# Vision-transformer kernel on one core: queries and keys produced with features in the rows, rotated with a shuffle of neighbouring rows

## The chip, the cores and the metric

One core of one Trainium2 chip. The metric is the device time of one execution, in microseconds (us). The kernel drives five engines from hand-written queues: TensorE (PE, matrix products and transposes), VectorE (DVE), ScalarE (ACT), GpSimd (POOL) and SyncE (SP, which issues DMAs).

## What is computed

64 images of 3 x 96 x 96 are cut into patches and embedded as 37 tokens of 256 features. Then one attention block (16 heads of 16, rotary embedding, causal), one gated feed-forward block, and a mixture of 8 experts, two for each token. What the change touches is the rotary embedding:

```python
def apply_rope(x, cos, sin):            # x: batch, position, head, 16 features
    xr = x[..., 0::2]
    xi = x[..., 1::2]
    or_ = xr * c - xi * s               # c, s: by position and feature pair
    oi_ = xr * s + xi * c
    return jnp.stack([or_, oi_], axis=-1).reshape(x.shape)
...
q = (x @ wq).reshape(b, s, N_HEADS, HEAD_DIM)
k = (x @ wk).reshape(b, s, N_HEADS, HEAD_DIM)
q = apply_rope(q, cos, sin)
k = apply_rope(k, cos, sin)
scores = jnp.einsum('bqhd,bkhd->bhqk', q, k) * scale
```

## The kernel before, in words

The 64 images are worked in four groups of 16 (`GROUPS`, `GI`). A group has 592 tokens (`GT`), in five tiles of 128, 128, 128, 128 and 80 tokens (`TILES`, `NT`), or in two halves of 296 (`HALF`, 8 images). All products are float32. After a setup and a head that prepares group 0, each group passes two sections. `mix(g)` is its attention in ten steps of one pair of images each; from group 1 on, the gate products of the group before run beside it. `unit(g)` is the output product (`wo`), the transposes `a2`, the gated feed-forward (`glu`, `up`, `w2`), and, between the last of these, the first part of the next group f = g + 1. In the order written out for TensorE in `unit_jobs`:

1. `a1`: the five tiles of the normalised tokens are transposed by TensorE; ScalarE applies gain and offset into `a1T` (features in the rows, tokens in the columns), two activations a tile (line 1077).
2. `qk` (line 790): tile by tile, `a1T` is the stationary operand and the 512 columns of the query and key weights stream. The result has tokens in the rows, so a head's feature pairs are neighbouring columns.
3. `rotate` on VectorE (lines 1465 and 1467): one product with the cosines over 512 columns, two products with the signed sines over 256 columns each, which read the even columns and write the odd ones and the other way round. All three read PSUM.
4. `rotated` on GpSimd (line 1266) adds the two.
5. `qkT` (line 798): TensorE transposes the sum in four blocks, and ScalarE copies it out (lines 1096 and 1097) to `kT` and, scaled, `qT`, with features in the rows.
6. `spread_keys` on GpSimd (line 1274) copies the keys of one pair of images into `kx`, masked by head. The score product waits for it.

`qk` and `qkT` alternate with the five `w2` jobs; then come the `v` jobs, then the transposes `y` of the finished rows, then score 0 of `mix(f)`. On VectorE the rotations stand between `unit_sum` 0 to 4 (the `w2` results), which are followed by `unit_statistics` and `unit_normal`; these make the rows that `y` transposes. On GpSimd `inverse_deviation`, which `unit_normal` waits for, follows the five `rotated`. In the head the same steps stand among the transposes of group 1's pixels (`patch`, line 769), for which VectorE's `take_pixels` (line 1430) must have run.

Every TensorE job takes the next PSUM bank in a ring: eight banks in the setup, head and unit sections, six in the mix sections (the score has bank 4, with 5 beside it), and a job waits until the bank's last user has been emptied. The class `Banks` counts this out of the job lists; an `out` job with an even number skips to an even place of the ring. So another list of jobs gives later jobs other predecessors in their banks.

Of the kernel before, what the change touches and what calls it, by code (L numbers as in the profile page):

```python
# [9 lines left out]
ALU = mybir.AluOpType  # L10
# [18 lines left out]
PATCHES = 2 * PK  # L29

# [25 lines left out]
PRIMED = 16  # L56
QK_RING = 3
# [4 lines left out]
C_COS = 2 * P  # L62
C_SIN = C_COS + NT * HD
C_IOTA = C_SIN + NT * HD
# [16 lines left out]
def constants():  # L81
    c = np.zeros((P, C_ALL), np.float32)
    p = np.arange(P)
    c[:, C_ID:C_ID + P] = np.eye(P)
    c[:, C_TRI:C_TRI + P] = p[:, None] < p[None, :]
    key = np.arange(SEQ)
    c[:, C_MASK:C_MASK + SEQ] = np.where(key[None, :] <= (p % PITCH)[:, None], 0.0, NEG)
    freqs = (np.float32(1.0) / np.float32(10000.0) ** (np.arange(0, HD, 2, dtype=np.float32) / np.float32(HD))).astype(np.float32)
    for t, (a, n) in enumerate(TILES):
        ang = (((a + p) % SEQ).astype(np.float32)[:, None] * freqs[None, :]).astype(np.float32)  # L90
        c[:, C_COS + t * HD:C_COS + (t + 1) * HD] = np.repeat(np.cos(ang), 2, axis=1)
        s = np.repeat(np.sin(ang), 2, axis=1)
        s[:, 0::2] *= -1
        c[:, C_SIN + t * HD:C_SIN + (t + 1) * HD] = s
# [47 lines left out]

VALUE_BATCHES = (range(0, 2), range(2, NT))
# [3 lines left out]
def head_jobs():  # L147
    return (
        [("embed", 0, 0), ("embed", 0, 1), ("embed", 0, 2)] + each_tile("table", 0) + [("small", 0, 0), ("embed", 0, 3), ("embed", 0, 4)]
        + [("a1", 0, 0), ("a1", 0, 1), ("a1", 0, 2), ("qk", 0, 0), ("qk", 0, 1), ("qk", 0, 2), ("a1", 0, 3), ("a1", 0, 4), ("qkT", 0, 0), ("qk", 0, 3)]  # L150
        + channel(1, 0) + [("qkT", 0, 1), ("qk", 0, 4), ("qkT", 0, 2)] + channel(1, 1) + [("v", 0, 0), ("v", 0, 1), ("qkT", 0, 3)]
        + channel(1, 2) + [("v", 0, 2), ("v", 0, 3), ("qkT", 0, 4), ("v", 0, 4)]
    )
# [59 lines left out]
def unit_jobs(g):  # L213
# [25 lines left out]
    if fresh:  # L239
        yield from each_tile("a1", f)  # L240
        yield from (("qk", f, 0), ("qk", f, 1), ("qk", f, 2), ("w2", g, 0), ("qkT", f, 0), ("qk", f, 3), ("w2", g, 1), ("qkT", f, 1),
                    ("qk", f, 4), ("w2", g, 2), ("qkT", f, 2), ("qkT", f, 3), ("w2", g, 3), ("qkT", f, 4), ("w2", g, 4))
    else:
        yield from each_tile("w2", g)
# [73 lines left out]
def build(nc, x, tok_W, tok_b, cls_token, pos_enc, wq, wk, wv, wo, w1, w2, w3, ln1_g, ln1_b, ln2_g, ln2_b,  # L318
# [3 lines left out]
    with ctx:  # L322
# [46 lines left out]
        front = Area("front", 2 * XC + 2 * GRID * P + QK_RING * 2 * D + 2 * 2 * D + DM * GT + PK * D + NT * D + DM * 2 * D + DM * D)  # L369
        xin = front.cut(2 * XC).rearrange("p (b n) -> p b n", b=2)  # L370
        xp = front.cut(2 * GRID * P).rearrange("p (u w n) -> p u w n", u=2, w=GRID)
        qk = front.cut(QK_RING * 2 * D).rearrange("p (b n) -> p b n", b=QK_RING)
        swapped = front.cut(2 * 2 * D).rearrange("p (b n) -> p b n", b=2)
# [160 lines left out]
        kT_ready = sem("kT_ready")  # L534
# [92 lines left out]
        def _(sp):  # L627
# [87 lines left out]
            all_read(sp, "qkT", LAST, range(NT))  # L715
# [39 lines left out]
        def _(pe):  # L755
# [27 lines left out]
            def project(g, t):  # L783
                a, n = TILES[t]
                vacant_for(pe, "qk", g, t)
                read_of(pe, "a1", g, t)
                if g == 0 and t == 0:
                    pe.wait_ge(proj_in, 16 * 3)
                for k in range(DM):
                    mm = pe.matmul(bank("qk", g, t)[0:n, :], a1T[:, k, a:a + n], wqk_s[:, k, :], start=(k == 0), stop=(k == DM - 1))  # L790
                filled(mm, "qk", g, t)

            def turn_queries(g, t):
                n = TILES[t][1]
                vacant_for(pe, "qkT", g, t)
                pe.wait_ge(qk_ready, g * NT + t + 1)
                for m in range(2 * DM):
                    mm = pe.transpose(bank("qkT", g, t)[:, m * P:m * P + n], qk[0:n, t % QK_RING, m * P:(m + 1) * P], ident[0:n, 0:n])
                filled(mm, "qkT", g, t)
# [11 lines left out]
            def score(g, i):  # L811
# [4 lines left out]
                if i == 0:  # L816
                    all_read(pe, "qkT", g, range(NT))
# [127 lines left out]
            def do(kind, g, i):  # L945
# [18 lines left out]
                elif kind == "qkT":  # L964
                    turn_queries(g, i)
# [102 lines left out]
        def _(act):  # L1068
# [23 lines left out]
            def queries(g, t):  # L1092
                a, n = TILES[t]
                full_of(act, "qkT", g, t)
                src = bank("qkT", g, t).rearrange("p (m n) -> p m n", m=2 * DM)
                act.activation(kT[:, :, a:a + n], src[:, DM:2 * DM, 0:n], ACT.Copy).then_inc(kT_ready, 1)
                emptied(act.activation(qT[:, :, a:a + n], src[:, 0:DM, 0:n], ACT.Copy, scale=float(HD) ** -0.5), "qkT", g, t)

# [52 lines left out]
            def do(kind, g, i):  # L1151
                if kind == "patch":
                    patch(g, i)
                elif kind == "a1":
                    turned("a1", a1T, g, i, S_G1, S_B1)
                elif kind == "a2":
                    turned("a2", a2T, g, i, S_G2, S_B2)
                elif kind == "y":
                    turned("y", yT, g, i)
                elif kind == "qkT":  # L1160
                    queries(g, i)
# [76 lines left out]
        def _(pool):  # L1238
# [24 lines left out]
            def rotated(g, t):  # L1263
                n = TILES[t][1]
                read_of(pool, "qk", g, t)
                pool.tensor_tensor(qk[0:n, t % QK_RING, :], qk[0:n, t % QK_RING, :], swapped[0:n, t % 2, :], ALU.add).then_inc(qk_ready, 1)  # L1266

            def spread_keys(g, i):
                last_tile = min(NT - 1, ((i + 1) * 2 * SEQ - 1) // P)
                pool.wait_ge(kT_ready, g * NT + last_tile + 1)  # L1270
# [54 lines left out]
            for t in range(NT):  # L1325
                rotated(0, t)
            spread_keys(0, 0)
            spread_keys(0, 1)
            for g in range(GROUPS):
# [14 lines left out]
                if fresh:  # L1344
# [4 lines left out]
                    for t in range(NT):  # L1349
                        rotated(f, t)  # L1350
                inverse_deviation(1, g, 0)
                inverse_deviation(1, g, 1)
                if g < LAST:
                    spread_keys(f, 0)
                    spread_keys(f, 1)
# [34 lines left out]
        def _(dve):  # L1390
# [62 lines left out]
            def rotate(g, t):  # L1453
                n = TILES[t][1]
                full_of(dve, "qk", g, t)
                if t >= QK_RING:
                    full_of(dve, "qkT", g, t - QK_RING)
                if t >= 2:
                    dve.wait_ge(qk_ready, g * NT + t - 1)
                src = bank("qk", g, t)[0:n, :].rearrange("p (h c) -> p h c", c=HD)  # L1460
                heads = 2 * HEADS

                def angles(at):
                    return con[0:n, at + t * HD:at + (t + 1) * HD].rearrange("p (a c) -> p a c", a=1)
                dve.tensor_tensor(qk[0:n, t % QK_RING, :].rearrange("p (h c) -> p h c", c=HD), src, angles(C_COS).to_broadcast([n, heads, HD]), ALU.mult)
                for e in range(2):
                    ins = dve.tensor_tensor(swapped[0:n, t % 2, :].rearrange("p (h c) -> p h c", c=HD)[:, :, e::2], src[:, :, 1 - e::2],  # L1467
                                            angles(C_SIN)[:, :, e::2].to_broadcast([n, heads, HD // 2]), ALU.mult)
                emptied(ins, "qk", g, t)
# [215 lines left out]
            def unit(g):  # L1685
# [28 lines left out]
                if fresh:  # L1714
                    for t in range(3):
                        rotate(f, t)
                unit_sum(g, 0)
                if fresh:
                    rotate(f, 3)
                unit_sum(g, 1)  # L1720
                if fresh:
                    rotate(f, 4)
# [46 lines left out]
            rotate(0, 0)  # L1769
            rotate(0, 1)  # L1770
# [124 lines left out]
```

## Time and profile before

| | |
|---|---|
| median of 3 runs | 616.41 us (611.62 to 618.12) |
| the profiled execution | 616.27 us, of which the span from first to last instruction is 614.2 us |
| mean granted TensorE clock | 0.975 of full speed |
| PE, DVE, ACT, POOL busy | 551.7, 357.8, 225.2, 175.8 us |

The profile is one execution. "Busy" is the time in which an instruction of the engine ran; "idle before" is the gap on that engine just ahead of a row, with the instruction that ended it. The share of an engine is a mean over sections that have different limits, so the sections are read one by one.

### The profile page before, as it was taken

To read this page: it belongs to the slowest core of one execution; us is meant where nothing else is said; L and a number is where in the kernel's file an instruction comes from. 1 tells how busy PE (TensorE), PEld (TensorE's weight loads), DVE (VectorE), ACT (ScalarE), POOL (GpSimd) and SP (SyncE) were. 2 spreads that over 40 slices of the span, in tenths; PEclk is the share of its full clock that TensorE was granted. 3 is DMA by queue.
4 is the path that set the end of the run, shared out by engine and by line. 5 is a ranking of instruction groups with operands and counts; after the bars stand their busy time and mean duration, and the time that the engine had idled before them with its cause. 6 is when DMAs were issued, how large, how long until landed. Compare 5 with 4: busy or idle time off the path is not lost. (4 is left out here: it accounts for less than half of the span.)

```text
span 614.2 us, 11398 instructions
## 1 busy us (share of the span) xinstructions
PE 551.7 (90%) x4295; PEld 416.0 (68%) x4295; DVE 357.8 (58%) x965; ACT 225.2 (37%) x540; POOL 175.8 (29%) x228
## 2 busy tenths in 40 slices
PE   2898897999999989999999999999999899998590
PEld 1765675667767778767767887768678678676140
DVE  1168576664587663874677556745876646536240
ACT  2315353341474532231665332313845231540030
POOL 2036452614364112222462032033551300100113
PEclk9999999899999999999999999999999999999596
DMA  7509030020100100310200100101092029630100
GB/s 177 160 9 336 28 93 1 2 8 1 51 26 7 41 1 1 91 29 0 63 20 3 39 1 2 41 1 48 27 351 69 2 66 378 219 104 1 60 1 7
DMA packets 26063, 39.34 MB, mean 64 GB/s; under 512 B 2942, under 2 KB 21536, under 8 KB 26007
## 3 DMA queue, kind: packets, MB, share of 16 engines
q1 hardware_dynamic: 23658, 36.72, 19.2%
q0 software_dynamic: 976, 0.47, 0.8%
q10 hardware_dynamic: 1374, 1.40, 0.7%
q8 instruction: 37, 0.61, 0.4%
q14 instruction: 18, 0.15, 0.1%
HBM read 30.99 MB, written 5.59 MB: 60 GB/s over the span
## 5 line engine op out<-in xcount | busy, mean ns | idle before, releaser
L882 PE MATMUL ps<-a2T,glu_area 128*128 128x296 f32 x352 | 90.4, 418 | 2.7 <-ACT a2T L1077 2.7
L882 PEld LDWEIGHTS ps<-a2T,glu_area 128*128 128x128 f32 x352 | 67.2, 193 | 23.3 <-issue 3.7
L905 PE MATMUL ps<-a2T,gate_area 128*128 128x296 f32 x256 | 72.3, 422 | 1.9 <-ACT a2T L1074 1.9
L915 PE MATMUL ps<-gate_area,hid 128*128 128x256 f32 (+1 forms) x320 | 73.3, 384 | 0.0
L1282 POOL TENSOR_TENSOR mix<-mix,share 128x592 f32<-128x592 f32 x32 | 39.8, 1244 | 93.3 <-DVE share L1488 92.2
L915 PEld LDWEIGHTS ps<-gate_area,hid 128*128 128x128 f32 (+1 forms) x320 | 57.1, 182 | 11.3
L780 PE MATMUL ps<-front,hid 128*128 128x256 f32 (+1 forms) x240 | 56.4, 393 | 1.4 <-ACT hid L1090 0.7
L905 PEld LDWEIGHTS ps<-a2T,gate_area 128*128 128x128 f32 x256 | 45.7, 190 | 16.6 <-issue 5.4
L894 PE MATMUL ps<-glu_area,hid 128*128 128x256 f32 (+1 forms) x240 | 54.4, 379 | 0.0
L780 PEld LDWEIGHTS ps<-front,hid 128*128 128x128 f32 (+1 forms) x240 | 44.3, 188 | 11.1 <-issue 2.9
L894 PEld LDWEIGHTS ps<-glu_area,hid 128*128 128x128 f32 (+1 forms) x240 | 43.3, 182 | 11.5 <-issue 4.4
L1111 ACT ACTIVATE mix<-ps 128x512 f32<-128x512 f32 x64 | 34.9, 601 | 40.5 <-PE ps L839 40.4
L1266 POOL TENSOR_TENSOR front<-front 128x512 f32<-128x512 f32 (+1 forms) x20 | 25.8, 1292 | 83.0 <-DVE front L1467 83.0
L1274 POOL TENSOR_TENSOR mix<-mix,con 128x296 f32<-128x296 f32 x64 | 46.1, 741 | 0.0
L1549 DVE SCALAR_TENSOR_TENSOR hid<-act_area 128x296 f32<-128x296 f32 x64 | 34.9, 545 | 14.0 <-ACT act_area L1148 14.0
L1147 ACT ACTIVATE act_area<-ps,gate_exp_bias 128x296 f32<-128x296 f32 x64 | 32.5, 507 | 25.3 <-PE ps L905 24.0
L790 PE MATMUL ps<-front 128*128 128x512 f32 (+1 forms) x80 | 36.6, 596 | 3.0 <-ACT front L1077 2.5
L1133 ACT ACTIVATE act_area<-ps 128x296 f32<-128x296 f32 x40 | 16.7, 418 | 57.4 <-PE ps L882 57.4
L1486 DVE TENSOR_REDUCE total<-mix 128x16 f32<-128x592 f32 x32 | 24.6, 770 | 20.5 <-ACT mix L1106 20.1
L1517 DVE SCALAR_TENSOR_TENSOR act_area<-act_area,ps 128x296 f32<-128x296 f32 (+1 forms) x48 | 21.9, 456 | 23.9 <-PE ps L882 20.7
L839 PE MATMUL ps<-con,mix 128*128 128x128 f32 x256 | 34.1, 276 | 0.0
L1148 ACT ACTIVATE act_area<-ps,gate_lin_bias 128x296 f32<-128x296 f32 x64 | 32.5, 507 | 0.0
(186 smaller groups left out, 854.3 us busy)
## 6 DMA issues: line engine op xcount, KB each, us to landing
front<-in_x SPq DMA_DIRECT2D x11, 576.0 KB, 6.6
mix<-in_L_ffn_exp_wo SPq DMA_DIRECT2D x7, 512.0 KB, 11.5
front<-in_L_ffn_exp_wi SPq DMA_DIRECT2D x3, 1024.0 KB, 9.8
front<-in_L_ffn_exp_wo SPq DMA_DIRECT2D x6, 512.0 KB, 10.0
mix<-in_L_ffn_exp_wi SPq DMA_DIRECT2D x3, 1024.0 KB, 9.8
glu_area<-in_L_ffn_exp_wi SPq DMA_DIRECT2D x2, 1024.0 KB, 6.5
glu_area<-in_L_attn_w SPq DMA_DIRECT2D x3, 640.0 KB, 6.8
token_rows<-y SPq DMA_DIRECT2D x3, 528.0 KB, 3.1
```

Source lines behind the costliest of these rows:

```text
L780: mm = pe.matmul(bank("embed", g, t)[0:n, 0:D], patT[:, k, a:a + n], WT[:, k, :], start=(k == 0), stop=(k == PK - 1))
L790: mm = pe.matmul(bank("qk", g, t)[0:n, :], a1T[:, k, a:a + n], wqk_s[:, k, :], start=(k == 0), stop=(k == DM - 1))
L839: mm = pe.transpose(bank("turn", g, i)[:, j * P:(j + 1) * P], src, ident)
L882: mm = pe.matmul(bank(kind, g, i)[:, 0:HALF], w[:, k, :], a2T[:, k, n * HALF:(n + 1) * HALF], start=(k == 0), stop=(k == DM - 1))
L894: mm = pe.matmul(bank("w2", g, t)[0:n, 0:D], gT[:, f, a:a + n], w2_s[:, f, :], start=(f == 0), stop=(f == GLU - 1))
L905: mm = pe.matmul(bank("gate", g, i)[:, 0:HALF], gwi_s[:, k, f * P:(f + 1) * P], yT[:, k, n * HALF:(n + 1) * HALF], start=(k == 0), stop=(k ...
L915: mm = pe.matmul(bank("logit", g, t)[0:n, 0:D], hidT[:, f, a:a + n], gwo_s[:, f, :], start=(f == 0), stop=(f == FT - 1))
L1111: emptied(act.activation(probsT[:, p % 2, r, :], bank("turn", g, 2 * p + r), ACT.Copy), "turn", g, 2 * p + r)
L1147: act.activation(ex[:, i % 3, :], bank("gate", g, i)[:, 0:HALF], ACT.Exp, bias=gate_exp_bias[:, f:f + 1])
L1274: last = pool.tensor_tensor(kx[:, i % 2, m, :, :], kT[:, m:m + 1, i * 2 * SEQ:(i + 1) * 2 * SEQ].to_broadcast([P, 4, 2 * SEQ]), con[:, C_H ...
L1282: pool.tensor_tensor(probs[:, s % 3, :, 0:SEQ], probs[:, s % 3, :, 0:SEQ], share[:, s % 2, :].rearrange("p (h a) -> p h a", a=1).to_broadc ...
L1549: dve.scalar_tensor_tensor(hidT[:, f, n * HALF:(n + 1) * HALF], ex[:, i % 3, :], LA, lin[:, i % 3, :], ALU.subtract, ALU.min).then_inc(hid ...
```

## The change

The stationary and the streaming operand of the query and key product change places: a block of 128 weight columns (128 features, 8 heads) is stationary, and half a group's tokens, 296 columns of `a1T`, stream. The result has features in the rows, so the transposes `qkT`, their copies by ScalarE and the semaphore `kT_ready` are gone. There are eight jobs in a group: two halves of the tokens by four blocks of features, keys first. The partner of a feature is now the neighbouring row: VectorE's `stream_shuffle` swaps neighbouring rows, reading PSUM, a second instruction multiplies PSUM by the cosines, and a third multiplies the swapped copy in place, SBUF by SBUF. The tables have a row for each feature and a column for each position; those for the queries hold the scale. GpSimd adds the two straight into `kT` or `qT`.

```diff
+PAIR_SWAP = [lane ^ 1 for lane in range(32)]
+CHUNKS_QK = 2 * DM
+TURNS = 2 * CHUNKS_QK
+def turn_columns(i):
+    h, c = i // CHUNKS_QK, i % CHUNKS_QK
+    return h, c, (0, GI // 2 * SEQ)[h], (GI // 2 * SEQ, GT)[h]
+def turns_for(b):
+    return CHUNKS_QK * (1 if b < GI // 2 else 2)
...
 def head_jobs():
-        + [("a1", 0, 0), ("a1", 0, 1), ("a1", 0, 2), ("qk", 0, 0), ("qk", 0, 1), ("qk", 0, 2), ("a1", 0, 3), ("a1", 0, 4), ("qkT", 0, 0), ("qk", 0, 3)]
-        + channel(1, 0) + [("qkT", 0, 1), ("qk", 0, 4), ("qkT", 0, 2)] + channel(1, 1) + [("v", 0, 0), ("v", 0, 1), ("qkT", 0, 3)]
-        + channel(1, 2) + [("v", 0, 2), ("v", 0, 3), ("qkT", 0, 4), ("v", 0, 4)]
+        + [("a1", 0, 0), ("a1", 0, 1), ("a1", 0, 2), ("qk", 0, 0), ("qk", 0, 1), ("qk", 0, 2), ("qk", 0, 3), ("a1", 0, 3), ("a1", 0, 4), ("qk", 0, 4)]
+        + channel(1, 0) + [("qk", 0, 5), ("v", 0, 0), ("v", 0, 1)] + channel(1, 1) + [("qk", 0, 6), ("v", 0, 2), ("qk", 0, 7)]
+        + channel(1, 2) + [("v", 0, 3), ("v", 0, 4)]
...
 def unit_jobs(g):
-        yield from (("qk", f, 0), ("qk", f, 1), ("qk", f, 2), ("w2", g, 0), ("qkT", f, 0), ("qk", f, 3), ("w2", g, 1), ("qkT", f, 1),
-                    ("qk", f, 4), ("w2", g, 2), ("qkT", f, 2), ("qkT", f, 3), ("w2", g, 3), ("qkT", f, 4), ("w2", g, 4))
+        yield from (("qk", f, 0), ("qk", f, 1), ("qk", f, 2), ("qk", f, 3), ("w2", g, 0), ("qk", f, 4), ("qk", f, 5), ("w2", g, 1),
+                    ("qk", f, 6), ("qk", f, 7), ("w2", g, 2), ("w2", g, 3), ("w2", g, 4))
...
+            def project(g, i):                                   # TensorE
+                h, c, a, e = turn_columns(i)
+                vacant_for(pe, "qk", g, i)
+                if i % CHUNKS_QK == 0:
+                    all_read(pe, "a1", g, [t for t in range(NT) if TILES[t][0] < e and TILES[t][0] + TILES[t][1] > a])
...
+                at = (D if c < DM else 0) + c % DM * P
+                for k in range(DM):
+                    mm = pe.matmul(bank("qk", g, i)[:, 0:e - a], wqk_s[:, k, at:at + P], a1T[:, k, a:e], start=(k == 0), stop=(k == DM - 1))
+                filled(mm, "qk", g, i)
...
-                if i == 0:
-                    all_read(pe, "qkT", g, range(NT))
+                if i == 0 or turns_for(2 * i + 1) > turns_for(2 * i - 1):
+                    pe.wait_ge(qk_ready, g * TURNS + turns_for(2 * i + 1))
...
+            def rotated(g, i):                                   # GpSimd
+                h, c, a, e = turn_columns(i)
+                pool.wait_ge(turned_in, g * TURNS + i + 1)
+                to = (kT if c < DM else qT)[:, c % DM, a:e]
+                pool.tensor_tensor(to, by_cos[:, i % QK_RING, 0:e - a], by_sin[:, i % QK_RING, 0:e - a], ALU.add).then_inc(qk_ready, 1)
...
                         front_deviations(f, b)
                     if g == 0:
                         empty_lists()
-                    for t in range(NT):
-                        rotated(f, t)
+                    for i in range(CHUNKS_QK):
+                        rotated(f, i)
+                    spread_keys(f, 0)
+                    spread_keys(f, 1)
+                    for i in range(CHUNKS_QK, TURNS):
+                        rotated(f, i)
                 inverse_deviation(1, g, 0)
                 inverse_deviation(1, g, 1)
-                if g < LAST:
-                    spread_keys(f, 0)
-                    spread_keys(f, 1)
...
+            def rotate(g, i):                                    # VectorE
+                h, c, a, e = turn_columns(i)
+                full_of(dve, "qk", g, i)
+                if g * TURNS + i >= QK_RING:
+                    dve.wait_ge(qk_ready, g * TURNS + i - QK_RING + 1)
+                src = bank("qk", g, i)[:, 0:e - a]
+                cos, sin = by_cos[:, i % QK_RING, 0:e - a], by_sin[:, i % QK_RING, 0:e - a]
...
+                step(dve.stream_shuffle(sin, src, PAIR_SWAP))
+                emptied(dve.tensor_tensor(cos..., src..., table(0), ALU.mult), "qk", g, i)
+                settle()
+                dve.tensor_tensor(sin..., sin..., table(1), ALU.mult).then_inc(turned_in, 1)
...
                 if fresh:
-                    for t in range(3):
-                        rotate(f, t)
+                    for i in range(4):
+                        rotate(f, i)
                 unit_sum(g, 0)
                 if fresh:
-                    rotate(f, 3)
+                    rotate(f, 4)
+                    rotate(f, 5)
                 unit_sum(g, 1)
                 if fresh:
-                    rotate(f, 4)
+                    rotate(f, 6)
+                    rotate(f, 7)
                 unit_sum(g, 2)
...
-            rotate(0, 0)                                         # head
-            rotate(0, 1)
+            for i in range(4):
+                rotate(0, i)
             dve.wait_ge(digits_in, 16)
...
-            rotate(0, 2)
+            rotate(0, 4)
+            take_pixels(1, 1)
+            rotate(0, 5)
+            rotate(0, 6)
+            take_pixels(1, 2)
+            rotate(0, 7)
             front_normal(0, 0)
-            rotate(0, 3)
-            take_pixels(1, 1)
-            rotate(0, 4)
             front_normal(0, 1)
-            take_pixels(1, 2)
```

## Rows read from the trace of the kernel before

**Rows 1.** The page, part 1: busy us and share of each engine

```profile
PE 551.7 (90%) x4295; PEld 416.0 (68%) x4295; DVE 357.8 (58%) x965; ACT 225.2 (37%) x540; POOL 175.8 (29%) x228
```

**Rows 2.** Busy time by stretch: bounds, length, each engine's busy us (count), clock, DMA

```profile
42.00:64.40 22.40, 19.20 (x100) 12.50 (x100) 16.80 (x39) 11.93 (x36) 12.77 (x13) 1.00 0.77 241
...
135.00:164.50 29.50, 28.88 (x126) 20.77 (x126) 14.07 (x36) 8.21 (x26) 10.97 (x13) 1.00 0.07 22
```

**Rows 3.** Timeline of unit 0: start us, us, what, count [idle before]

```profile
110.23 4.10 PE L882 MATMUL ps<-a2T,glu_area 128*128 128x296 f32 x11
...
125.63 7.89 PE L882 MATMUL ps<-a2T,glu_area 128*128 128x296 f32 x31
...
133.35 1.18 PE L761 MATMUL ps<-con,z 128*128 128x128 f32 x10
...
134.42 3.52 ACT L1077 ACTIVATE front<-ps,small 128x128 f32<-128x128 f32 x10
...
135.37 5.39 PE L790 MATMUL ps<-front 128*128 128x512 f32 x12 [0.84 <-ACT front L1077]
...
140.59 2.75 PE L894 MATMUL ps<-glu_area,hid 128*128 128x256 f32 x12
...
143.18 0.60 PE L798 MATMUL ps<-con,front 128*128 128x128 f32 x4
...
159.01 4.48 PE L808 MATMUL ps<-front 128*128 128x256 f32 x20
...
163.96 0.66 PE L761 MATMUL ps<-con,y 128*128 128x128 f32 x4 [0.25 <-ACT v_last L1102]
```

**Rows 4.** Timeline of VectorE: the old rotation, and the chain behind unit_sum 2

```profile
45.48 0.68 DVE L1465 TENSOR_TENSOR front<-ps,con 128x512 f32<-128x512 f32 x1
...
46.08 0.74 DVE L1467 TENSOR_TENSOR front<-ps,con 128x256 f32<-128x256 f32 x2
...
152.94 0.43 DVE L1529 TENSOR_TENSOR mix<-ps,mix 128x256 f32<-128x256 f32 x1 [1.31 <-PE ps L894]
...
156.75 1.05 DVE L1416 TENSOR_SCALAR y<-mix,mv,rstd 128x256 f32<-128x256 f32 x3
```

**Rows 5.** Groups by line and shape, GpSimd: busy us, mean ns

```profile
L1274 POOL TENSOR_TENSOR mix<-mix,con 128x296 f32<-128x296 f32 x64 | 46.1, 741 | 0.0
```

**Rows 6.** Timeline in mix 1: GpSimd and VectorE at the same time

```profile
169.28 1.28 POOL L1282 TENSOR_TENSOR mix<-mix,share 128x592 f32<-128x592 f32 x1 [4.66 <-DVE share L1488]
...
169.74 1.15 DVE L1549 SCALAR_TENSOR_TENSOR hid<-act_area 128x296 f32<-128x296 f32 x1 [0.21 <-ACT act_area L1148]
```

**Rows 7.** Timeline of the head

```profile
41.20 2.20 ACT L1077 ACTIVATE front<-ps,small 128x128 f32<-128x128 f32 x6 [18.33 <-PE ps L761]
...
48.14 1.36 DVE L1775 CAST digits<-mix 128x40 bf16<-128x40 f32 x2
...
56.01 1.21 PE L769 MATMUL ps<-con,front 96*128 96x96 f32 x12 [1.76 <-DVE front L1430]
...
59.86 1.21 PE L769 MATMUL ps<-con,front 96*128 96x96 f32 x12 [0.44 <-DVE front L1430]
...
64.44 0.32 PE L823 MATMUL ps<-mask_bf,ident_bf 64*64 64x296 bf16 x4 [0.47 <-ACT v_last L1102]
```

**Rows 8.** Timeline where mix sections end: jobs that waited for a bank

```profile
100.34 4.58 PE L872 MATMUL ps<-wo_s,attnT 128*128 128x256 f32 x20 [0.92 <-DVE attnT L1495]
...
219.75 1.18 PE L769 MATMUL ps<-con,front 96*128 96x96 f32 x12 [1.34 <-DVE attnT L1495]
...
476.75 1.99 PE L872 MATMUL ps<-wo_s,attnT 128*128 128x256 f32 x8 [0.30 <-ACT mix L1111]
477.05 0.49 DVE L1495 SCALAR_TENSOR_TENSOR attnT<-ps,con,mix 128x74 f32<-128x74 f32 x2 [0.45 <-ACT mix L1120]
```

**Rows 9.** The granted clock around a stall, and after it (PE alone)

```profile
106.00:108.00 2.00, 0.56 (x4) 1.00 0.00 0
...
110.00:112.00 2.00, 2.00 (x6) 0.50 0.03 8
```

More of the change, by code:

```diff
@@ L56 @@
 PRIMED = 16
+CHUNKS_QK = 2 * DM
+TURNS = 2 * CHUNKS_QK
 QK_RING = 3
 C_ID, C_TRI = 0, P
-C_COS = 2 * P
-C_SIN = C_COS + NT * HD
-C_IOTA = C_SIN + NT * HD
+C_TURN = 2 * P
+C_IOTA = C_TURN + 4 * SEQ
 C_TOK = C_IOTA + NT * EXPERTS
@@ L88, in constants @@
     freqs = (np.float32(1.0) / np.float32(10000.0) ** (np.arange(0, HD, 2, dtype=np.float32) / np.float32(HD))).astype(np.float32)
-    for t, (a, n) in enumerate(TILES):
[L90 to L94, printed above, removed]
+    ang = (key.astype(np.float32)[None, :] * freqs[(p % HD) // 2][:, None]).astype(np.float32)
+    sign = np.where(p % 2 == 0, -1.0, 1.0).astype(np.float32)[:, None]
+    for j, scale in enumerate((1.0, HD ** -0.5)):
+        c[:, C_TURN + 2 * j * SEQ:C_TURN + (2 * j + 1) * SEQ] = np.cos(ang) * np.float32(scale)
+        c[:, C_TURN + (2 * j + 1) * SEQ:C_TURN + (2 * j + 2) * SEQ] = np.sin(ang) * sign * np.float32(scale)
+    for t, (a, n) in enumerate(TILES):
         c[:, C_IOTA + t * EXPERTS:C_IOTA + (t + 1) * EXPERTS] = np.where(p[:, None] < n, np.arange(EXPERTS)[None, :], -1)
@@ L368, in build @@
         XC = PATCH * SIDE
-        front = Area("front", 2 * XC + 2 * GRID * P + QK_RING * 2 * D + 2 * 2 * D + DM * GT + PK * D + NT * D + DM * 2 * D + DM * D)
+        QW = GT - GI // 2 * SEQ
+        front = Area("front", max(2 * XC + 2 * GRID * P + 2 * QK_RING * QW + DM * GT + PK * D + NT * D + DM * 2 * D + DM * D, 6 * DM * FF))
         xin = front.cut(2 * XC).rearrange("p (b n) -> p b n", b=2)
         xp = front.cut(2 * GRID * P).rearrange("p (u w n) -> p u w n", u=2, w=GRID)
-        qk = front.cut(QK_RING * 2 * D).rearrange("p (b n) -> p b n", b=QK_RING)
-        swapped = front.cut(2 * 2 * D).rearrange("p (b n) -> p b n", b=2)
+        by_cos, by_sin = (front.cut(QK_RING * QW).rearrange("p (b n) -> p b n", b=QK_RING) for _ in range(2))
         a1T = front.cut(DM * GT).rearrange("p (k n) -> p k n", k=DM)
@@ L533, in build @@
         v_in = [sem(f"values_in{h}") for h in range(2)]
-        kT_ready = sem("kT_ready")
+        turned_in = sem("rotation_parts_ready")
         exp_ready = sem("exp_ready")
@@ L714, in _ @@
             full_of(sp, "v", LAST, NT - 1)
-            all_read(sp, "qkT", LAST, range(NT))
+            sp.wait_ge(qk_ready, TURNS * GROUPS)
             for e in range(3):
@@ L781, in embed @@
                 filled(mm, "embed", g, t)
[L783 to L787, printed above, removed]
+            def project(g, i):
[3 more added lines that the diff above has]
+                    all_read(pe, "a1", g, [t for t in range(NT) if TILES[t][0] < e and TILES[t][0] + TILES[t][1] > a])
+                if g == 0 and i == 0:
                     pe.wait_ge(proj_in, 16 * 3)
+                at = (D if c < DM else 0) + c % DM * P
                 for k in range(DM):
[L790 to L799, printed above, removed]
+                    mm = pe.matmul(bank("qk", g, i)[:, 0:e - a], wqk_s[:, k, at:at + P], a1T[:, k, a:e], start=(k == 0), stop=(k == DM - 1))
+                filled(mm, "qk", g, i)
             def value(g, t):
@@ L963, in do @@
                     project(g, i)
-                elif kind == "qkT":
-                    turn_queries(g, i)
                 elif kind == "v":
@@ L1090, in patch @@
                 emptied(act.activation(dst, src, ACT.Copy), "patch", g, i)
[L1092 to L1097, printed above, removed]
             def value(g, t):
@@ L1159, in do @@
                     turned("y", yT, g, i)
-                elif kind == "qkT":
-                    queries(g, i)
                 elif kind == "v":
@@ L1261, in front_deviations @@
                     pool.tensor_tensor(rstd[:, which, own], var_eps[:, which, own], minus_half[:, own], ALU.pow).then_inc(rstd_ready[which], 1)
[L1263 to L1266, printed above, removed]
+            def rotated(g, i):
[3 more added lines that the diff above has]
+                pool.tensor_tensor(to, by_cos[:, i % QK_RING, 0:e - a], by_sin[:, i % QK_RING, 0:e - a], ALU.add).then_inc(qk_ready, 1)
             def spread_keys(g, i):
-                last_tile = min(NT - 1, ((i + 1) * 2 * SEQ - 1) // P)
-                pool.wait_ge(kT_ready, g * NT + last_tile + 1)
+                pool.wait_ge(qk_ready, g * TURNS + turns_for(2 * i + 1))
                 if i >= 2:
@@ L1324, in _ @@
                 front_deviations(0, b)
-            for t in range(NT):
-                rotated(0, t)
+            for i in range(CHUNKS_QK):
+                rotated(0, i)
             spread_keys(0, 0)
             spread_keys(0, 1)
+            for i in range(CHUNKS_QK, TURNS):
+                rotated(0, i)
             for g in range(GROUPS):
@@ L1348, in _ @@
                         empty_lists()
-                    for t in range(NT):
-                        rotated(f, t)
+                    for i in range(CHUNKS_QK):
+                        rotated(f, i)
+                    spread_keys(f, 0)
+                    spread_keys(f, 1)
+                    for i in range(CHUNKS_QK, TURNS):
+                        rotated(f, i)
                 inverse_deviation(1, g, 0)
                 inverse_deviation(1, g, 1)
-                if g < LAST:
-                    spread_keys(f, 0)
-                    spread_keys(f, 1)
             pool.wait_ge(row_out, PRIMED + 16 * STORES * GROUPS)
@@ L1451, in second_normal, with table @@
                 normal(3, g, b, z, h0[g % 2], z1_ready)
[L1453 to L1469, printed above, removed]
+            def rotate(g, i):
[5 more added lines that the diff above has]
+                cos, sin = by_cos[:, i % QK_RING, 0:e - a], by_sin[:, i % QK_RING, 0:e - a]
+                def table(j):
+                    at = C_TURN + (2 * (c // DM) + j) * SEQ
+                    return con[:, at:at + SEQ].rearrange("p (a s) -> p a s", a=1).to_broadcast([P, (e - a) // SEQ, SEQ])
+                step(dve.stream_shuffle(sin, src, PAIR_SWAP))
+                emptied(dve.tensor_tensor(cos.rearrange("p (b s) -> p b s", s=SEQ), src.rearrange("p (b s) -> p b s", s=SEQ), table(0), ALU.mult), "qk", g, i)
+                settle()
+                dve.tensor_tensor(sin.rearrange("p (b s) -> p b s", s=SEQ), sin.rearrange("p (b s) -> p b s", s=SEQ), table(1), ALU.mult).then_inc(turned_in, 1)
             def largest(g, s):
```

## The prediction

> **What bounds the kernel now.** The page first: TensorE is busy 551.7 of 614.2 us, VectorE 357.8, GpSimd 175.8 [rows 1]. A mean hides sections, so the busy time by stretch comes next. Where the edited jobs of groups 1 to 3 stand (135.0 to 164.5 us, and twice more alike), TensorE is busy 28.88 of 29.50 us and VectorE 14.07; in the head (42.0 to 64.4 us) it is 19.20 of 22.40 and VectorE 16.80 [rows 2]. So in three of four places TensorE alone sets the time and what leaves its queue is gained; in the head VectorE is nearly as late. Then the timelines, for what TensorE waits for at each end.
>
> **Groups 1 to 3, TensorE.** From the first `qk` job to the first `v` job it is 159.01 - 135.37 = 23.64 us, nearly without a gap. Five `w2` jobs lie in it, each 143.18 - 140.59 = 2.59 us, 12.95 in all [rows 3]; the five `qk` and five `qkT` jobs are the rest, 10.69 us. The new job has the shape of the feed-forward products (128 rows by 296 columns, float32): 31 instructions in 133.35 - 125.63 = 7.72 us, 0.249 each [rows 3]. Eight jobs of four instructions: 7.97 us. Removed minus added: 2.72 us a group. ScalarE's ten copies a group go too; they stood in no wait of TensorE here, worth nothing.
>
> **What comes back.** Old `qk` 0 needed `a1` tile 0 only; new `qk` 0 streams columns of tiles 0, 1 and 2. ScalarE writes the ten activations of `a1T` from 134.42 on, 0.352 each (3.52 / 10). Two were done at 135.12 and TensorE started 0.25 later, after 0.84 idle. Six are done at 136.53, so TensorE starts at 136.78: 1.41 us more idle [rows 3]. `qk` 4 (tiles 2 to 4) comes four jobs and a `w2` later and finds them done at 137.94. Net 2.72 - 1.41 = 1.31 us a group, three groups: 3.9 us.
>
> **VectorE and GpSimd there.** A 512-column product from PSUM is followed 0.60 us later by the next instruction [rows 4]: 1.04 ns a column (I take one column a cycle) and 0.067 fixed. For 296 columns 0.375. The old tile: 0.60 plus two products in 0.66 (0.33 each), 1.26, five times 6.3 us. A new turn: shuffle, product, product, 1.13 us; its wait and the loading of the shuffle's pattern I put at 0.15: 1.3 us, eight times 10.4. The shuffle has no row. Its lower bound is that of a copy, 0.375, and nothing excludes that a row exchange runs at the speed of a slower shape; I take 0.375, since all plain shapes of VectorE lie at this rate, and keep 1.7 as the other end (rival 3).
> In the Trainium skill, VectorE: DVE Perf Modes, "The perf-mode tier table", a stream shuffle of 2048 columns takes about 2400 ns; by that, as an estimate, 296 columns cost 0.35 us, and the sum stays.
> Counted from TensorE's start S: `w2` 2 ends at S + 15.8 (eight `qk` jobs, three `w2`). VectorE ends its last turn near S + 15.0 and adds `w2` 2 at S + 16.1. From there to the normalised rows it was 156.75 - 152.94 = 3.8 us [rows 4], so they start at S + 19.9, and TensorE wants them at S + 12.95 + 7.97 + 4.3 (`v`) = S + 25.2. 5.3 us of cover hide the 4 us that VectorE gains. GpSimd's new order puts two `spread_keys` (four instructions, 0.74 each [rows 5]) and four adds ahead of `inverse_deviation`: turns 0 to 3 are added by S + 7.5, the keys spread by S + 10.5, the last add ends near S + 16, and the variances come at S + 17.6. Nothing waits. Queued behind VectorE's new wait for GpSimd (turn i for the add of turn i - 3) are `unit_sum` 0 to 2, which the same cover holds. The 0.25 us before `y` 1 [rows 3] go, as its bank's last user is now an earlier `v` job.
>
> **The head.** `qk` 0 now waits for six activations: 41.20 + 2.20 + 0.25 = 43.65 [rows 7], 1.5 later than before. Then four jobs to 47.6, `a1` 3 and 4, ScalarE's four activations, and `qk` 4 at 49.7. VectorE: from 45.6 four turns to 50.8, the digits block of about 1.5 (two casts 1.36 [rows 7]) to 52.3, turn 4 to 53.6, then `take_pixels` 1 (1.0 to 2.1 us) to 54.6 to 55.7. TensorE has patches 0, `qk` 5 and `v` 0 and 1 ahead and is there at 54.5, so it starts patches 1 at 54.8 to 55.9; before it was 56.01 after a wait of 1.76 [rows 7]. Likewise patches 2 start at 59.6 to 60.7 (before 59.86), and score 0 at 62.9 to 64.0, against 64.44. Gain 0.5 to 1.5, I take 1.0. VectorE's last turn and `front_normal` end at about 64, when that score is ready.
>
> **The banks.** Eight jobs a group in place of ten move the ring. I counted the predecessor of each job out of the two lists. Four places change a wait [rows 8]. `wo` 0 of group 0 stood behind `out` 14 and waited 0.92; now it stands behind a score emptied long ago: gain 0.92. The first patch job of unit 1 also stood behind `out` 14 and waited 1.34; now it is behind `out` 12: gain 1.34. `wo` 0 of group 2 comes behind `out` 14, with four patch jobs (1.0 us) as cover: loss 0.3. `wo` 0 of group 3 comes behind `out` 12, two jobs before it, which VectorE takes at 477.05: start near 477.5 in place of 476.75, loss 0.75. Net gain 1.2. The uncertain part is whether VectorE is free to use the earlier starts: bounds 0.3 and 2.3.
>
> **The sum.** 3.9 + 1.0 + 1.2 + 0.2 = 6.3 us off the profiled execution's 616.27: 610.0; that execution stands 0.14 under the median, so 610.1.
>
> **Rivals.** (1) *The port.* The sine product is the first instruction of the rotation with both inputs in SBUF. In mix 1 a VectorE instruction with two SBUF inputs started at 169.74 while a GpSimd product ran from 169.28 to 170.56; it took 1.15 us, and ended 0.3 after GpSimd [rows 6]. Other 296-column forms take 0.46. If each turn loses one GpSimd instruction (0.74 [rows 5]), a turn is 2.05 us. In groups 1 to 3 that ends at S + 18.9 for turn 7, rows at S + 23.4 with the sum, still before S + 25.2. In the head four turns are 3.0 us later ahead of `take_pixels` 1, of which about 2.5 reach TensorE: the head's gain turns into a loss of 1.5, time 612.6. Against it: the adds of one turn run while VectorE reads PSUM for the next.
> The Trainium skill, SBUF — State Buffer, "SBUF: two separate sides", calls the pair an exclusive lock, held for the whole instruction, also for a VectorE instruction with two SBUF inputs; the trace agrees here (1.15 against 0.46 us).
> (2) *The clock.* Before the new `qk` 0 TensorE has 1.18 us of transposes and then 2.25 idle. After a thin stretch (0.56 us busy of 2.0 at 106 to 108 us) the granted clock fell to 0.50, 1.2 GHz, at 110 to 112 us [rows 9], and 11 products took 4.10 instead of 2.74 us [rows 3], with the transposes ahead about 1.6 us lost. If it falls at all three places: +4.8, time 614.9. Against it: the head's stretch around the 1.76 us wait of [rows 7] kept 1.00 [rows 2].
> (3) *Slower: the shuffle makes VectorE the bound.* With a turn of R us the rows come at S + 6 + 8R, and TensorE wants them at S + 25.2: VectorE decides from R = 2.4, a shuffle of 1.5 us. At a shuffle of 2.1 (R = 3.0) each group loses 4.8 - 1.3 = 3.5 and the head about 6 (eight turns 13.6 us later, less the old slack of VectorE): 616 + 10 + 6 = 632. Against it: no row of VectorE is that slow for its columns.
> (4) *Bank gains don't come* (VectorE late, or the wait moves to the next job): 611.3. (5) *More than summed*: the idle before `qk` 0 is refilled and the bank bounds are at their best: 607.
> That the change doesn't do what it says (as many transposes) is excluded by the job lists.
>
> **Chances.** Forecast 0.53, port 0.12, clock 0.14, shuffle 0.05, banks 0.08, more 0.08. Of the runs before, 616.41 was the middle of 611.62 to 618.12, so about 1% (6.2 us, 610.2) is what can be told from nothing. The forecast lies on that line: half of its 0.53 counts as faster, with rival 5 and a little of the head and banks at their better ends 0.40. Slower 0.06, with a hundredth for the unforeseen; the rest 0.54. The range takes in rivals 1, 2, 4 and most of 5: 606.0 to 616.0.
>
> **What would show it.** Four instructions of 296 columns every 1.0 us for `qk`; no line like 798; idle before the first `qk` of groups 1 to 3 of 2.25 us from ScalarE; turns of 1.3 us on VectorE; first `v` 20.9 us after the first `qk`; no wait for VectorE at the first patch of unit 1, and one of about 1 us at `wo` 0 of group 3; granted clock 1.00 after the new gaps. It is wrong if TensorE waits for normalised rows before `y`, if the shuffle takes over 1 us, or if the gap ahead of `qk` 0 lowers the clock.

## The result, and the profile after

| | median of 20 runs | lowest to highest |
|---|---|---|
| before | 613.91 us | 609.19 to 618.26 |
| after | 610.17 us | 608.22 to 614.89 |

The ratio is 0.9949, with a 95% interval of [0.9924, 0.9974]: 3.1 us less. The change is real and less than 1%. The profiled execution of after took 608.22 us, 8.0 under the profiled one of before, but the one of before lay above its median and the one of after below its own; the medians are 3.7 apart. Of the 8.0, 40.78 - 38.41 = 2.4 us lie ahead of the first `a1` transpose of the head, where nothing was edited, 3.6 between it and the wait ahead of the last positions (the mixture's routing, line 1573 before and 1570 after), and 2.0 behind that. So two single profiles must be compared section by section. Ratios below leave out slow executions: one of the kernel with the gap filled (669.75 us at a mean granted clock of 0.83) and two of the one with the banks back (615.99 and 617.14 us).

The page after, part 1: TensorE 11.3 us less and VectorE 11.0 more than in [rows 1], ScalarE 12.8 less.

```profile
PE 540.4 (89%) x4263; PEld 417.0 (69%) x4263; DVE 368.8 (61%) x1033; ACT 212.4 (35%) x500; POOL 176.6 (29%) x240
```

What TensorE waited for in after: us in total, times, longest. The second row is the new one. In the same view of before ScalarE's activations ahead of `qk` cost 2.5 us in three waits, with 0.5 more in the head that had no cause by the profile; now five waits have 10.2: 2.06 in the head, 2.24 and twice 2.23 in groups 1 to 3, and 1.47 ahead of `qk` 4 of the head.

```profile
PE ps L782 <- DVE front L1429: 11.4, 4, 9.4
PE ps L805 <- ACT front L1082: 10.2, 5, 2.2
...
PE ps L774 <- DVE z L1415: 3.5, 3, 2.5
```

The end of unit 0 in after, which answers to [rows 3]: start, us, what, count, idle before.

```profile
130.14 1.18 PE L774 MATMUL ps<-con,z 128*128 128x128 f32 x10
133.56 5.92 PE L805 MATMUL ps<-front 128*128 128x296 f32 x16 [2.24 <-ACT front L1082]
139.31 2.75 PE L901 MATMUL ps<-glu_area,hid 128*128 128x256 f32 x12
141.90 2.16 PE L805 MATMUL ps<-front 128*128 128x296 f32 x8
...
156.24 4.48 PE L815 MATMUL ps<-front 128*128 128x256 f32 x20
160.56 0.82 PE L774 MATMUL ps<-con,y 128*128 128x128 f32 x6
```

And the same place a group later.

```profile
260.48 1.18 PE L774 MATMUL ps<-con,z 128*128 128x128 f32 x10
263.89 4.23 PE L805 MATMUL ps<-front 128*128 128x296 f32 x16 [2.23 <-ACT front L1082]
267.95 2.75 PE L901 MATMUL ps<-glu_area,hid 128*128 128x256 f32 x12
...
285.40 4.56 PE L815 MATMUL ps<-front 128*128 128x256 f32 x20
```

The queue is the same in both, and in both the idle time ahead of `qk` is the 2.2 us that was foreseen. But 16 instructions, start to start, take 139.31 - 133.56 = 5.75 us in the first and 267.95 - 263.89 = 4.06 in the second. The granted clock says why (TensorE's busy time by stretch; the number behind the count is the clock): after the first gap it fell to 0.50, 1.2 GHz, after the second it stayed at 1.00, 2.4 GHz.

```profile
132.00:134.00 2.00, 0.44 (x1) 0.90 0.00 0
134.00:136.00 2.00, 2.00 (x5) 0.50 0.00 0
136.00:138.00 2.00, 2.00 (x7) 0.74 0.00 0
138.00:140.00 2.00, 2.00 (x10) 1.00 0.03 8
262.00:264.00 2.00, 0.11 (x1) 1.00 0.00 0
264.00:266.00 2.00, 2.00 (x9) 1.00 0.04 8
```

In this profile it also fell at the new gap of the head (16 instructions in 47.05 - 41.29 = 5.76 us), in group 0 around the `a2` transposes, as in before [rows 9], and once in the setup (0.50 from 22 to 24 us), ahead of every edited job. Where dense products follow, a fall costs 1.7 to 1.8 us: 5.75 or 5.76 in place of 4.0.

VectorE in the head: one turn (the three instructions of a rotation), from shuffle to shuffle, is 46.39 - 45.26 = 1.13 us; its three instructions follow each other at 0.38, 0.37 and 0.38.

```profile
45.26 0.49 DVE L1463 STREAM_SHUFFLE front<-ps 128x296 f32<-128x296 f32 x1
...
45.64 0.45 DVE L1464 TENSOR_TENSOR front<-ps,con 128x296 f32<-128x296 f32 x1
...
46.01 0.46 DVE L1466 TENSOR_TENSOR front<-front,con 128x296 f32<-128x296 f32 x1
...
46.39 0.49 DVE L1463 STREAM_SHUFFLE front<-ps 128x296 f32<-128x296 f32 x1
```

The places of [rows 8]: after `out` of group 3, `wo` 0 now waits 0.94 us; the waits of 0.92 (group 0) and 1.34 (unit 1) are gone.

```profile
470.75 1.99 PE L879 MATMUL ps<-wo_s,attnT 128*128 128x256 f32 x8 [0.94 <-DVE attnT L1492]
```

### The profile page after: what moved, and what is told of

It reads as the page before. It is cut to its first block and busy times, and to the rows that moved or that the text cites. A ratio compares the mean times of both kernels' runs of the same rounds, so it can differ in the third digit from the quotient of the medians.

```text
span 606.4 us, 11362 instructions
## 1 busy us (share of the span) xinstructions
PE 540.4 (89%) x4263; PEld 417.0 (69%) x4263; DVE 368.8 (61%) x1033; ACT 212.4 (35%) x500; POOL 176.6 (29%) x240
## 5 line engine op out<-in xcount | busy, mean ns | idle before, releaser
L1263 POOL TENSOR_TENSOR mix<-front 128x296 f32<-128x296 f32 x32 | 26.7, 836 | 75.4 <-DVE front L1466 75.4
L805 PE MATMUL ps<-front 128*128 128x296 f32 x128 | 38.0, 447 | 10.2 <-ACT front L1082 10.2
L805 PEld LDWEIGHTS ps<-front 128*128 128x128 f32 x128 | 25.8, 206 | 18.6 <-issue 13.0
## 6 DMA issues: line engine op xcount, KB each, us to landing
mix<-in_L_ffn_exp_wo SPq DMA_DIRECT2D x7, 512.0 KB, 10.5
```

What stands on the lines that cost most here:

```text
L805: mm = pe.matmul(bank("qk", g, i)[:, 0:e - a], wqk_s[:, k, at:at + P], a1T[:, k, a:e], start=(k == 0), stop=(k == DM - 1))
```

## The experiments

My theory after the result: the queue gives back about 6 us, and at some of the four longer gaps ahead of `qk` 0 the granted clock falls and takes about half of it. The main rival: the falls are not the gaps' work. Each kernel ran with the kernel before beside it on the same chip. The changed kernel again, the gap in the kernel before, the gap filled and the banks back shared one chip (before: 614.51 us); the others shared a second (before: 616.87 us), without the changed kernel.

**The changed kernel again.** No edit.

> The changed kernel again, as the measure for the runs beside it. Theory: 3 us under the kernel before (ratio near 0.995). The work on TensorE gives about 6 us, and in some executions the granted clock falls at one or more of the four gaps ahead of the first qk job of a group (2.06 us in the head, 2.23 in groups 1 to 3), at 1.8 us each time. Rival: the clock's falls have nothing to do with those gaps and are as many in the kernel before; then every profile shows them elsewhere, and the difference stays near 6 us in the profiles too.

610.03 us, ratio 0.9925 [0.9889, 0.9961]. In its profile the clock fell at the head's gap and at group 1's, and not at those of groups 2 and 3, as before. It agrees with the first result, and serves as the measure for the other kernels on its chip.

**Only the gap, in the kernel before.**

```diff
             def project(g, t):
                 vacant_for(pe, "qk", g, t)
+                if t == 0:
+                    all_read(pe, "a1", g, BATCHES[0])
                 read_of(pe, "a1", g, t)
```

> The kernel before, with one wait more: the first qk job of each group waits for the a1 tiles 0, 1 and 2, as the changed kernel's does. Nothing else is changed. Theory: idle ahead of qk 0 rises from 0.84 to 2.24 us three times and from 0.5 to 2.0 in the head, 5.7 us, and the clock falls there in some executions, 1.8 to 4 us more in the mean: 7 to 9 us over the kernel before. Rival (no clock in it): 5.7 us or, if the head absorbs its part, 4.2.

625.10 us against 614.51, ratio 1.0162 [1.0109, 1.0216]: 10.0 us by the ratio, over the 7 to 9 of the theory, though these lie in its interval (6.7 to 13.3). Its profile: 2.34 us idle at each of the three places (0.84 before), 4.5 us in all, and 2.17 in the head. In the head the wait grew by 1.7 and the clock fell (1.7 more), and 2.4 of these 3.4 us reach score 0: from the first `a1` transpose it is 65.89 - 39.79 = 26.1 us, where before has 64.44 - 40.78 = 23.66. The clock fell too at group 1's gap and once more at 496 us, 1.7 to 1.8 each, where the profile of before has none. 4.5 + 2.4 + 3.5 = 10.4; from the first `a1` transpose to the wait ahead of the last positions the two profiles differ by 536.48 - 525.95 = 10.5. The third fall is not at an edited place: it follows a wait of 1.95 us that every kernel here has, ahead of the first feed-forward product of unit 3 (at 488.51 us in before, where the clock kept 1.00). Whether the edit brought it on is not shown. Here are that row and the fall at group 1's gap: twelve instructions of 512 columns take 6.8 us start to start, in place of 5.22 in [rows 3].

```profile
496.37 12.89 PE L884 MATMUL ps<-a2T,glu_area 128*128 128x296 f32 x44 [1.95 <-ACT a2T L1079]
...
138.62 6.99 PE L792 MATMUL ps<-front 128*128 128x512 f32 x12 [2.34 <-ACT front L1079]
145.45 2.75 PE L896 MATMUL ps<-glu_area,hid 128*128 128x256 f32 x12
```

The rival without the clock, 4.2 to 5.7, is out: the interval begins at 6.7. At group 1, where the clock fell behind it, a wait 1.5 us longer cost 3.2; in groups 2 and 3, where it didn't, 1.5 each.

**The gap filled.** `w2` 0 goes ahead of `qk` 0.

```diff
 def unit_jobs(g):
-        yield from (("qk", f, 0), ("qk", f, 1), ("qk", f, 2), ("qk", f, 3), ("w2", g, 0), ("qk", f, 4), ...
+        yield from (("w2", g, 0), ("qk", f, 0), ("qk", f, 1), ("qk", f, 2), ("qk", f, 3), ("qk", f, 4), ...
 # VectorE
...
+                unit_sum(g, 0)
                 if fresh:
                     for i in range(4):
                         rotate(f, i)
-                unit_sum(g, 0)
```

> In groups 1 to 3 the product w2 0 (2.59 us) runs between the a1 transposes and qk 0, where TensorE stood idle for 2.24 us; VectorE's unit_sum 0 moves ahead of its rotations. Theory (the gap is a price of its own, and the clock falls in it): the idle time goes, 3 x 2.24 = 6.7 us, and the clock stays at 1.00 there, 0 to 1.8 us each: 7 to 10 us under the changed kernel. Rival 1 (the clock falls in some executions wherever the gap is): 6.7 us. Rival 2 (the wait for ScalarE's activations only moves to a later job, or VectorE's rotations come later and y waits for rows): 0 to 2 us.

602.02 us, ratio 0.9785 [0.9731, 0.9840]: 8.0 us under the changed kernel beside it. TensorE has no wait left there:

```profile
129.35 1.18 PE L774 MATMUL ps<-con,z 128*128 128x128 f32 x10
130.37 2.79 PE L901 MATMUL ps<-glu_area,hid 128*128 128x256 f32 x12
133.00 6.14 PE L805 MATMUL ps<-front 128*128 128x296 f32 x24
```

Between the first `qk` of the head and the wait ahead of the last positions it is 551.09 - 40.10 = 511.0 us here and 562.02 - 42.58 = 519.4 in the changed kernel's profile: 8.4 = 3 x 2.23 + one fall less (1.7). "The wait only moves" (0 to 2 us) is out. The times alone can't tell rival 1's 6.7 from 8.0, since the two ratios leave about 5 to 13 us; that a fall of the clock went with the gap is read from one profile of each kernel. It was run again, on the second chip:

> The kernel with w2 0 ahead of qk 0 again, as the measure for the run beside it and for more executions of it. Theory: 12 to 13 us under the kernel before (ratio near 0.979), clock at 1.00 at the ends of units 0 to 2, and a fall in the head and ahead of a2 in group 0. Rival (the first result was luck in the clock): ratio at 0.985 or above.

599.45 us against 616.87, ratio 0.9742 [0.9694, 0.9791]. The clock was at 1.00 at the ends of units 0 to 2. In this profile it did not fall in the head either, though the gap of 2.1 us is there; it fell at 474 us instead, behind the same wait of 1.95 us in unit 3 as above. The head without a fall:

```profile
44.07 4.23 PE L805 MATMUL ps<-front 128*128 128x296 f32 x16 [2.06 <-ACT front L1082]
...
60.45 1.21 PE L782 MATMUL ps<-con,front 96*128 96x96 f32 x12 [1.00 <-DVE front L1429]
...
63.35 0.32 PE L830 MATMUL ps<-mask_bf,ident_bf 64*64 64x296 bf16 x4
```

This version is the fastest of all here. It is 12.5 and 17.4 us under before on the two chips; by the intervals it is at least 9.8 and 12.9.

**The banks back.** Two places of the ring are left out behind `qk` 7.

```diff
 class Banks:
     def section(self, jobs, ring):
...
             self.uses[bank] += 1
+            if kind == "qk" and i == TURNS - 1:
+                self.turn += 2
```

> After qk 7 of every group two places of the ring of PSUM banks are left out, so that all later jobs have the banks and predecessors of the kernel before. Theory: the waits of 0.92 us (wo 0 of group 0) and 1.34 us (first patch job of unit 1) come back, the wait at wo 0 of group 3 falls from 0.94 to 0.30, and the time is 1.2 us over the changed kernel (0.3 to 2.3), little more than what five rounds tell. Rival (the ring doesn't matter, the waits move): 0, and the same total of idle time on TensorE.

613.59 us, ratio 0.9992 [0.9955, 1.0030]; over the changed kernel by 3.6 us, or 4.1 by the ratios, of which the intervals leave about 1 to 7. The theory's 1.2 is at the low end of that. The profile is sharper. The waits of 0.92 and 1.34 are back, `wo` 0 of group 3 has 0.29 in place of 0.94, and two small ones are back too, 0.47 ahead of score 0 and 0.25 at `y`: 0.92 + 1.34 - 0.65 + 0.47 + 0.25 = 2.3 us.

```profile
60.34 0.32 PE L832 MATMUL ps<-mask_bf,ident_bf 64*64 64x296 bf16 x4 [0.47 <-ACT v_last L1102]
...
96.25 3.94 PE L881 MATMUL ps<-wo_s,attnT 128*128 128x256 f32 x17 [0.92 <-DVE attnT L1494]
```

From the first `qk` of the head to the same late wait it is 559.00 - 39.05 = 520.0 us, 0.5 more than in the changed kernel, whose profile has one fall more (1.7): 2.2. The theory missed the two small waits. The profiled execution was the fastest of its kernel, 606.17 us at a mean clock of 0.974, where the other ten in the ratio had 0.964 to 0.969 and 612.0 to 614.1 us; so the rest of the 3.6 is probably falls of the clock that this profile doesn't show. The ring is a term of this change, and not a small one. The rival, no effect, is out by the waits that came back.

**How much cover VectorE has.** In groups 1 to 3 the shuffle is made three times, then five times.

```diff
+                for _ in range(2 if g else 0):      # 4 in the second kernel
+                    step(dve.stream_shuffle(sin, src, PAIR_SWAP))
+                    settle()
                 step(dve.stream_shuffle(sin, src, PAIR_SWAP))
```

> The changed kernel with every shuffle of groups 1 to 3 made three times, each waited for (the two more write what the last one writes). A turn on VectorE grows from 1.14 us to about 2.2. Theory: the cover holds, since the normalised rows then come at S + 6 + 8 x 2.2 = S + 23.6, S being the start of the first qk job, and TensorE wants them at S + 25.2: no change against the changed kernel, within 0.5 us, though VectorE works 25 us more in the three groups. Rival (VectorE is the bound already): 8 us a group, 25 us in all.

608.37 us, ratio 0.9893 [0.9833, 0.9954]: no dearer than the changed kernel, whose two ratios are 0.9949 and 0.9925. A turn is 2.20 us (the first shuffles of two turns start at 135.74 and 137.94), and TensorE has the waits of the changed kernel and no other: from the first `a1` transpose to the wait ahead of the last positions it is 522.41 us here and 522.32 there, with the same three falls. About 25 us more of turns on VectorE (24 turns, 1.07 longer) cost 0.1.

> The same with every shuffle made five times: a turn of about 3.3 us. Theory: past the point of 2.4 us a turn, the rows come at S + 32.4, 7.2 us late in each of three groups: 21 us over the changed kernel, with TensorE waiting for VectorE ahead of the y transposes. Rival (the queues have more slack than I count): under 10 us.

637.52 us, ratio 1.0343 [1.0280, 1.0406]: 29 us over the kernel with two more, where the theory had 21 over the changed one; a turn is 3.25 us (136.34 to 139.59). TensorE's new waits are these: for banks that the rotation holds (at the `v` jobs), for the rows (at `y`), and for what stands behind them.

```profile
PE ps L815 <- DVE front L1467: 7.8, 5, 2.1
...
PE ps L774 <- DVE y L1415: 4.1, 2, 3.1
PE ps L774 <- DVE found L1619: 3.7, 2, 3.2
```

These are 15.6 us. The rest of the 29 I put down to the clock, 0.943 in the mean against 0.971 in the two profiles, which fell around those stretches in all three groups, twice for long (300 to 312 and 440 to 452 us); the theory had no clock in it. The two runs hold the point, put at 2.4 us a turn, between 2.2 and 3.25; the first wait that came up was the banks', not the rows'.

**A second gap, in group 0.** On top of `w2` 0 ahead.

```diff
-EMBED_STEPS = (0, 1, 3, 5, 7)
+EMBED_STEPS = (0, 1, 3, 5)
...
 def unit_jobs(g):
...
+    if g == 0:
+        yield ("embed", 1, 4)
     yield from (("a2", g, 0), ("a2", g, 1), ("a2", g, 2))
...
 # VectorE
+                if g == 0:
+                    embed(1, 4)
```

> The kernel with w2 0 ahead of qk 0, and one edit more, in group 0: the embedding product of group 1's last tile (2.66 us) moves from step 7 of mix 0 to the place behind the wo products of unit 0, ahead of the a2 transposes, where TensorE sat idle for 2.51 us in every profile so far and where the granted clock fell in every one. Theory: the clock stays at 1.00 there (1.8 us) and the idle time is used (2.0 to 2.5 us): 3 to 4.5 us under the kernel with w2 0 ahead. Rival 1 (the step in mix 0 stays as long as it was, limited by its chain through all engines): 1.8 us from the clock alone. Rival 2 (the fall there has another cause than the gap): it falls all the same, 2 us.

601.11 us against 599.45 for the kernel beside it, ratios 0.9754 [0.9707, 0.9800] and 0.9742: no gain. The 2.51 us wait ahead of `a2` is gone and the clock fell all the same, only earlier, and for longer:

```profile
96.00:98.00 2.00, 1.61 (x69) 0.74 0.04 8
98.00:100.00 2.00, 2.00 (x10) 0.50 0.00 0
100.00:102.00 2.00, 2.00 (x6) 0.50 0.00 0
102.00:104.00 2.00, 2.00 (x7) 0.56 0.00 0
```

What came ahead is the end of mix 0, which without the embedding product is short transposes and small products with waits: 2.13 us for GpSimd at 95.39, where none was.

```profile
95.39 1.06 PE L848 MATMUL ps<-con,mix 128*128 128x128 f32 x8 [2.13 <-POOL mix L1280]
```

From score 0 to the first `a1` transpose of unit 0 it is 132.62 - 62.83 = 69.8 us, and 131.28 - 63.35 = 67.9 without the second edit: 1.9 longer. Filling one gap had opened another. Both of my theory's parts failed here, the idle time and the clock. Rival 1 was right that the step stays as long as it was, and wrong on the clock; rival 2 was right that the clock falls all the same, but its 2 us of gain didn't come.

## Why the prediction came out as it did, point by point

The time was met, 610.1 for 610.17, and by luck to that closeness: two errors cancel. The sum said 6.3 us off, and the medians have 3.7, the ratio 3.1; and it started from 616.41, the median of three, where twenty runs give 613.91, 2.5 lower. What TensorE's queue gives was summed nearly right. The term that was wrong is the clock, which the sum put at nothing.

- *TensorE in groups 1 to 3*, 2.72 us a group. Right: in group 2 it was 291.15 - 267.01 = 24.14 us from the first `qk` to the first `v`; now 285.40 - 263.89 = 21.51, 2.63 less.
- *The wait for six activations*, 1.41 more. Right: 2.24 and 2.23 against 0.84.
- *VectorE*: turns of 1.3 us, measured 1.13 where GpSimd was idle and 1.22 beside one of its adds. The shuffle's follower starts 0.38 behind it, as taken from the nearest rows. The chain behind came out as counted: in group 2, with S = 263.89, `w2` 2 was added at 279.98 (S + 16.1, as foreseen) and the rows started at 283.35 (S + 19.5, foreseen 19.9). The estimate from the Trainium skill (VectorE: DVE Perf Modes, "The perf-mode tier table"), 0.35, was near the trace's 0.38 too. Its pattern load shows 0.01 us. Rival 3 is out for this change. Its point, 2.4 us a turn, lies between the 2.2 and 3.25 of the experiments with more shuffles, but its path is only part of the price: at 3.25 the banks that the rotation holds were the first wait. (With rival 1's turn of 2.05, rival 3's S + 6 + 8R gives rows at S + 22.4 and not the S + 23.4 of rival 1; it changes no chance.)
- *GpSimd*: the adds took 0.84 in the mean, where I used 0.74; nothing waited for it.
- *The head*: 1.0 us forecast, 0.5 to 1.5 as its range. From the first `a1` transpose to score 0 it was 23.66 us (40.78 to 64.44) and is 23.38 (38.41 to 61.79), with a fall in it. What it is without the fall shows in the second profile of the filled kernel, whose head has the same jobs and kept its clock: 63.35 - 41.19 = 22.16 (41.19 is its first `a1` transpose). So the queue gives 1.5, and the fall costs 1.2 here and not 1.8, as part of it goes into waits for VectorE. The step that was too small is the last one, from patches 2 to score 0: 2.9 us in place of 3.3. Behind patches 2 the queue now has two `v` jobs and no `qkT`, and the wait of 0.47 at the bank of score 0 is gone.
- *The banks*: 1.2 and 0.2 at `y` forecast. The foreseen loss of 0.3 at group 2 didn't show; 0.92 + 1.34 - 0.64 + 0.25 = 1.9.
- *The port* (rival 1): of 32 sine products the median took 0.53 us, beside the end of a GpSimd add, and the undisturbed ones 0.45; beside `spread_keys` they took up to 0.78, and three that began 0.17 to 0.18 us after an add did took 0.95. That is 0.1 us a turn in the mean (0.56 for 0.46), all under cover, where rival 1 priced 0.74. The lock that the Trainium skill states (SBUF — State Buffer, "SBUF: two separate sides") agrees with the 0.95: one add ran from 144.94 to 145.74, and the product beside it from 145.12 to 146.07.
- *The clock* (rival 2), with a chance of 0.14 and a price of 1.6 us a place: this is the step that failed. Falls behind the new gaps took 1.7 us in group 1 and 1.2 in the head, in this profile at two of four places, the head's among them, which I had taken as safe. Nine profiles have the gap of 2.1 us in the head: it fell in eight (not in the second of the filled kernel). Six have it in group 1: it fell in five (not in the one with the banks back). The same six have it in groups 2 and 3: it fell in one of twelve places (group 3 with five shuffles). I had argued from one stretch of the head that kept its clock.

The whole: from the first `a1` transpose to the wait ahead of the last positions, before took 566.73 - 40.78 = 525.95 us with one fall and after 560.73 - 38.41 = 522.32 with three, 3.6 less. The two new falls took 1.7 and 1.2, and the one that both have, in group 0, cost 0.4 more in after (from the first feed-forward product to `a1`, 23.55 for 23.12 us). So the queue gave 3.6 + 3.3 = 6.9 us. Term by term it is three times 2.63 - 1.40, 1.5 in the head and 1.9 at the banks, 7.1 us, for the 6.3 of the forecast.

The profiles are one execution each; for the others the runs give a mean granted clock, without places. On the first chip it is 0.9737 for before (23 executions) and 0.9689 for the changed kernel (12). By 0.0048 of 610 us that is 2.9 us, an estimate, as the mean counts idle stretches too. The other two kernels with the gaps have 0.9672 and 0.9667, the filled one has 0.9734. On the second chip the means don't sort that way (0.9719 for before, 0.9735 for the four executions with two more shuffles), because the kernel before is itself uneven. On the first chip 13 of its 23 executions had a mean clock of 0.975 to 0.978 and a median of 611.4 us, and 10 had 0.968 to 0.971 and a median of 617.6; on the second, 8 of 11 were of the latter kind. That spread is wider than the change's 3.7 us, and it moves every ratio here.

What stays open: why group 1's gap lowers the clock and the same gap in groups 2 and 3 nearly never does; why the 1.95 us wait in unit 3, the same in all kernels, was followed by a fall in three profiles of ten; and where the executions of before near 617.6 us lose their clock. The profiled one took 616.27 with a mean clock of 0.975 and is not of that kind. I have the rows, not the reason.

## What to carry to other kernels

Where TensorE is the bound, a new wait on it costs its length and perhaps the clock behind it: add up both, and look first for a job that is ready and can stand in the gap. Here that one swap in the queue was worth 8.0 us beside the changed kernel, over twice the change itself. A ring of banks that is counted out of job lists is part of every edit of these lists: compare each job's predecessor before and after.

## What the runs showed of the hardware that I had not expected

A wait of TensorE that was 1.5 to 1.7 us longer in four places cost 10.0 us, of which some 5 went with the granted clock at 0.50, a third of that at a place that was not edited. Filling a gap with a job taken from elsewhere (2.51 us idle filled) can leave the loss where it was: the clock then fell ahead of the filled gap, behind the place the job was taken from, and by the slices the loss is an estimated 3.4 us instead of 1.7 (8 us at 0.74, 0.50, 0.50 and 0.56). A stream shuffle of 128 rows by 296 float32 columns from PSUM takes 0.485 us in the median (0.38 start to start), close to the product of that width beside it (0.45, and 0.37).
